# Loading x and u on ScalarE's DMA queue instead of between the adjacency blocks of the sync engine's queue

## What was changed

Before, the sync engine issues the first quarter of x and u, then three adjacency blocks, the second quarter, two blocks, the third quarter, two blocks, the fourth quarter, and then blocks. After, its queue begins with adjacency blocks, and ScalarE issues all eight transfers of x and u ahead of its other work.

```diff
@@ sync engine
-            def load_xu(c):
-                part = slice(c * CT * D, (c + 1) * CT * D)
-                sp.dma_start(x_stage[:, part], x[:, part]).then_inc(xu_loaded[c], 16)
-                sp.dma_start(u_stage[:, part], u[:, part]).then_inc(xu_loaded[c], 16)
-
-            load_xu(0)
             staged = True
             for n, (i, j, slot, used, added) in enumerate(loads):
...
                 sp.dma_start(adj_slots[:, slot], adj[i, j]).then_inc(slot_loaded[slot], 16)
-                if n in (2, 4, 6):
-                    load_xu(n // 2)
@@ scalar engine
+            for c in range(CHUNKS):
+                part = slice(c * CT * D, (c + 1) * CT * D)
+                act.dma_start(x_stage[:, part], x[:, part]).then_inc(xu_loaded[c], 16)
+                act.dma_start(u_stage[:, part], u[:, part]).then_inc(xu_loaded[c], 16)
 
             for c in range(CHUNKS):
                 tiles = slice(c * CT, (c + 1) * CT)
```

## What the kernel has to compute

```python
x_drop = x * (u >= 0.1) / 0.9
x1 = layernorm(x + adj @ x_drop)
deg = clip(sum(adj, axis=1) + 1, 1, None)
h = (adj @ x1 + x1) / deg
z = relu(concat([x1, h], axis=1) @ W + b)
out = layernorm(x1 + z / max(norm(z, axis=1), 1e-12))
```

## The kernel as it stood

| | before |
|---|---|
| median of 3 runs | 1011.78 us (1010.3 to 1012.79) |
| time of the profiled execution, its span | 1010.04 us, 1008.3 us |
| TensorE (PE) busy | 937.7 us, 93% |
| VectorE (DVE) busy | 778.2 us, 77% |
| ScalarE (ACT) busy | 49.6 us, 5% |
| DMA moved | 353.25 MB, mean 350 GB/s |
| the sync engine's queue (q1) | 49296 packets, 350.38 MB, 86.9% of 16 engines |
| ScalarE's queue (q10) | 8320 packets, 2.10 MB, 0.9% |
| ScalarE's activation table load | starts at 0.74 us, takes 1.28 us |
| first row sum on VectorE | starts at 32.98 us |
| the sync queue's longest sum of waits, for row sums (L369) | 512.2 us, 170 times |

### One profiled run, no edit

How to read it: one execution, slowest core, us unless ns; L and a number is a source line. 1 busy time by engine, 2 the same in 40 slices (tenths; PEclk the granted TensorE clock), 3 DMA queues, 4 the chain that set the end, 5 groups by cost and what they waited for, 6 DMA issues and landing times.

```text
span 1008.3 us, 12078 instructions
## 1 busy us (share of the span) xinstructions
PE 937.7 (93%) x4992; PEld 331.6 (33%) x4992; DVE 778.2 (77%) x861; ACT 49.6 (5%) x97; POOL 1.8 (0%) x10
## 2 busy tenths in 40 slices
PE   4669797989999999999999999999999999998994
PEld 1122232323333333333333333333333333344441
DVE  1799999999999897878694874865855896927777
ACT  2100000000000000000000000000000000011111
POOL 0000000000000000000000000000000000000000
PEclk9998899999999999999999999999999999999998
DMA  9999888889898989898899989889799886889941
GB/s 365 410 423 420 337 356 319 350 309 418 334 389 353 406 349 420 361 424 331 366 368 404 404 309 396 345 330 422 277 384 422 317 316 238 336 318 374 420 161 32
DMA packets 57671, 353.25 MB, mean 350 GB/s; under 512 B 14352, under 2 KB 14352, under 8 KB 15376
## 3 DMA queue, kind: packets, MB, share of 16 engines
q1 hardware_dynamic: 49296, 350.38, 86.9%
q10 hardware_dynamic: 8320, 2.10, 0.9%
HBM read 350.36 MB, written 2.10 MB: 350 GB/s over the span
## 4 chain that ended last, share of the span: by engine, by line
PE 69%; DVE 24%; issue 3%; DMA 2%; SPq 1%; ACT 0%; DVEq 0%
PE psum L534 45%; PE psum L543 21%; DVE sums L368 10%; DVE sums L369 8%; DMA adj_slots<-in_u 2%; PE psum L637 1%; DVE sums L366 1%; PE psum L622 1%; PE psum L591 1%; SPq L253 1%; PE psum L557 1%; DMA adj_slots<-in_adj 0%; PE psum L563 0%; DVE sums_folded L376 0%; SPq L240 0%
## 5 line engine op out<-in xcount | busy, mean ns | idle before, releaser
L534 PE MATMUL psum<-adj_slots,feats 128*64 128x512 f32 x2048 | 682.4, 605 | 29.9 <-DMA adj_slots<-in_adj 19.8
L591 PE MATMUL psum<-adj_slots,feats 128*64 128x512 f32 x960 | 420.8, 593 | 0.0
L534 PEld LDWEIGHTS psum<-adj_slots,feats 128*64 128x64 f32 x2048 | 212.5, 140 | 456.9 <-issue 403.4
L368 DVE TENSOR_TENSOR sums<-sums,adj_slots 128x1024 f32<-128x1024 f32 x240 | 293.6, 1224 | 20.8 <-DVE sums L369 0.5
L369 DVE TENSOR_TENSOR sums<-sums,adj_slots 128x1024 f32<-128x1024 f32 x240 | 294.0, 1225 | 8.3
L543 PE MATMUL psum<-adj_slots,feats 128*64 128x512 f32 x1088 | 258.0, 596 | 8.7 <-DVE feats L405 8.7
L543 PEld LDWEIGHTS psum<-adj_slots,feats 128*64 128x64 f32 x1088 | 82.2, 138 | 168.6 <-issue 155.2
L591 PEld LDWEIGHTS psum<-adj_slots,feats 128*64 128x64 f32 x960 | 130.5, 137 | 0.0
L420 DVE TENSOR_TENSOR agg<-psum,agg 128x512 f32<-128x512 f32 (+1 forms) x49 | 33.7, 688 | 99.9 <-PE psum L543 90.3
L298 ACT COPY agg<-psum 128x512 f32<-128x512 f32 x16 | 9.4, 586 | 563.9 <-PE psum L534 437.0
L396 DVE TENSOR_TENSOR work<-psum,feats 128x256 f32<-128x256 f32 x16 | 6.7, 421 | 27.1 <-PE psum L563 27.1
(11 more groups left out here) (47 smaller groups left out, 171.8 us busy)
## 6 DMA issues: line engine op xcount, KB each, us to landing
adj_slots<-in_adj SPq DMA_DIRECT2D x330, 1024.0 KB, 7.8
adj_slots<-in_x SPq DMA_DIRECT2D x4, 512.0 KB, 14.6
adj_slots<-in_u SPq DMA_DIRECT2D x4, 512.0 KB, 15.3
out<-feats ACTq DMA_DIRECT2D x8, 256.0 KB, 4.6
w_par<-in_w SPq DMA_DIRECT2D x6, 16.0 KB, 17.0
bias<-in_b SPq DMA_DIRECT2D x1, 32.0 KB, 13.8
```

The source lines that it names most:

```text
L368: then(nc.vector.tensor_tensor(sums[:, :], sums[:, :], left, ALU.add))
L534: yield nc.tensor.matmul(UP[k % 2][h * D:(h + 1) * D, :], feats[:, v.j * TPB + t, 0:D], blk[:, t, :], start=not seen[h], stop=not todo[h])
L591: done = nc.tensor.matmul(LOW[k % 2], feats[:, v.j * TPB + t, D:2 * D], adj_slots[:, v.slot, t, :], start=not lows, stop=lows == lows_todo ...
```

## On the chip

New time over old: 1.0024, so close to no change.

| | before | after |
|---|---|---|
| median of 18 runs each | 1011.65 us (1009.64 to 1012.90) | 1013.88 us (1012.26 to 1015.84) |
| profiled execution, its span | 1010.04 us, 1008.3 us | 1014.45 us, 1012.6 us |

The ratio is 1.0024, 95% interval 1.0018 to 1.0031: the change costs 2.2 us by the medians, about 1.8 to 3.1 us by the interval. So it is a small loss, but a real one: the whole interval lies above 1.

The account below looks back on a forecast made before the run. VectorE was taken to bound the kernel up to 273 us, TensorE after. The fourth quarter's 2.4 us delay passes to the end: 1011.8 + 2.4 = 1014.2 us, given as 1014.3 us, 8 times in 10 between 1008 and 1017.5.

Parts of the forecast that it names:

- VectorE sets the time up to about 270 us, and its row sums begin behind the mask of the fourth quarter of x and u: VectorE, busy 226.5 of 240 us from 33 to 273 us, is the limit there; its run begins behind that mask, 31.84 us.
- The queues take turns by packet: On the DMA engines, two competing queues alternate packet by packet: x or u packets have 4 KB, adjacency packets 8 KB.
- The size: Each quarter of x and u passes with 2 MB of adjacency in 7.5 us; the fourth lands at 34.2 us, 2.4 us later.
- TensorE starts later but catches up: TensorE's later start is made up in its holes, 34 us of them from 33 to 273 us.
- 1.3 us more if ScalarE loads its activation table first: At the start on ScalarE: loading its table first would add 1.3 us to the forecast 1014.2 us.
- The rival forecast: If queues share by bytes, x and u complete at about 24.2 us, VectorE starts 7.6 us earlier: 1004 us; chance of faster 0.19.

## Review

### Why the prediction was right

The main cause: with both queues busy, the 16 DMA engines moved as many packets for one queue as for the other (1,110 and 1,084 from 5 to 34 us). An x or u packet has 4 KB and an adjacency packet 8 KB, so the last quarter of x and u landed behind eight adjacency blocks instead of seven, 2.6 us later; VectorE's row sums, which set the pace up to about 270 us, began 2.6 us later (35.58 against 32.98 us), and the median time rose by 2.2 us. With the rows of x and u alone made longer, 8 KB in place of 4 KB (two quarters in one transfer) over the same 128 partitions, on the same queue and from the same start, the kernel took 1004.4 us, 7.4 us less than before the change.

Point by point:

- *VectorE sets the time up to about 270 us, and its row sums begin behind the mask of the fourth quarter of x and u.* Right. Each run moved the first row sum and the time together, in either direction:

| what was run | first row sum, against before | median, against before |
|---|---|---|
| x and u first, sync engine's queue | -15.3 us | -14.2 us |
| x and u first, ScalarE's queue, blocks only then | -13.0 us | -9.3 us |
| with the blocks, rows of 8 KB over 128 partitions | -7.3 us | -7.4 us |
| the change itself, rows of 4 KB | +2.6 us | +2.2 us |
| with the blocks, rows of 8 KB over 64 partitions | +7.7 us | +7.5 us |
| with the blocks, rows of 2 KB | +13.2 us | +12.8 us |

  In the second row VectorE waited 3.6 us for adjacency blocks behind its first sum, which is the part of the shift that didn't arrive.

- *The queues take turns by packet.* Right. It was read from the 256 KB stores at the end of the kernel before, of which the longest needed 24.9 us; the working accounted for about 20 us of them. The queues' packets (count, MB, share of 16 engines) from 936 to 945 us of that kernel, where such a store runs beside adjacency blocks, say it directly:

```profile
q1 hardware_dynamic: 495, 3.65, 96.0%
q10 hardware_dynamic: 493, 0.13, 6.2%
```

  The store counts 1,040 packets and a block 144, so turns by whole transfers would not give equal counts. The kernel after (1,110 against 1,084) and the one with rows of 2 KB (673 against 675 from 5 to 20 us) agree, but there a transfer of either queue counts 144 packets, and turns by whole transfers would fit as well. The Trainium skill, in "DMA: Bandwidth & Descriptors", section "Queues, rings and completion order", says that each DMA engine goes round robin between the queues that have work, at packet granularity. The trace agrees in that both queues move in the same stretches; that their counts come out equal is what the runs add. By the Trainium skill a whole packet, typically 9 to 17 descriptors and so not the single row of the profile, passes before a switch; no run here shows how many go in one turn, only that the counts are equal over some microseconds.

- *The size: with 2 MB of blocks beside each, a quarter takes 7.5 us, so the fourth lands at 34.2 us and costs 2.4 us.* Right. The masks started at 11.72, 19.40, 26.92 and 34.43 us, 7.6 us apart on average, the fourth 2.6 us late. The sum of 1014.2 us, given as 1014.3 us, met 1013.88 us.

- *TensorE starts later but catches up.* Right. It started at 15.12 instead of 10.07 us. With x and u ahead of all blocks it started later still, at 17.67 us, and that kernel took 997.9 us. Nor does TensorE's clock explain the times: from 60 to 120 us its granted clock was 0.89 before, 0.88 after and 0.80 with rows of 2 KB, and VectorE was busy 56.5 to 56.6 of these 60 us in all three.

- *1.3 us more if ScalarE loads its activation table first.* This did not happen: the first issue is at 0.74 us, and the table load stands behind the eight issues, at 4.95 us.

- *The rival forecast: the queues share by bytes, the fourth quarter is there 7.6 us earlier, and the time is 1004 us.* The turns are not by bytes. But its consequence was met closely once the packets of both queues were made equal: 7.3 us earlier and 1004.4 us.

Why issuing the last u 7 us earlier gained nothing: the DMA engines were full from 5 us on (412 GB/s from 5 to 34 us after the change, and 416 before), so only the order of the bytes could change. The Trainium skill, in "DMA: Bandwidth & Descriptors", section "Issuing engines are not separate DMA queues", says that transfers of different issuing engines run on the same 16 DMA engines and interleave, and that several issuers only save issue time. The trace agrees in the rate: alone, the fourth quarter was ready at 15.00 us by ScalarE's queue and at 15.16 us by the sync engine's. But the second queue changed more than the issue time here, for it changed the order in which the bytes landed.

### What to carry to other kernels

Moving a load to a second queue while the DMA engines are full is in itself no way to have it early. In these runs it gave that load a share set by the ratio of the two queues' packet sizes, where both transfers covered all 128 partitions. If a small load gates an engine that sets the pace, put it ahead of the large ones in the same queue (14.2 us gained here), or, on a queue of its own, make its rows as long as those that it competes with (7.4 us). Before judging such a change, find the engine that sets the pace in that stretch and the last transfer that its first work waits for: here it was VectorE, and the kernel in which TensorE started 7.6 us later than before was the fastest of all.

### What the runs showed of the hardware beyond what was expected

- Transfers that cover 64 of the 128 partitions slowed the traffic of both queues. With x and u rows of 8 KB over 64 partitions, the engines moved 262 GB/s from 5 to 12 us; the same rows over 128 partitions gave 426 GB/s. The engines were as busy in either: the shares of the two queues add up to 102.5% and 101.1%. The size of the transfers is not the reason: those of the change itself are of 512 KB too, over 128 partitions, and moved 387 GB/s. A packet of the adjacency queue took, on average, 7 us x 16 engines x 0.553 / 128 = 0.48 us instead of 7 x 16 x 0.497 / 195 = 0.29 us, though the adjacency transfers themselves had not changed. The Trainium skill, "SBUF — State Buffer", section "Door 1: The DMA port swizzle (why `[64,N]` ≈ `[32,N]`)", says that a DMA's bandwidth depends on how many of the 16 SBUF ports its partitions reach, and its table puts partitions 0 to 63 on the even ports only. The measured loss goes that way; that the ports are the cause wasn't tested.
- A transfer of many short rows is a cheap neighbour. While the weights and the bias went through the sync engine's queue (from 20 to 34 us, mean packet 4.0 KB), x and u in rows of 2 KB got a third of the bytes; from 5 to 20 us, beside blocks alone (mean packet 7.2 KB), they got a fifth.
